# Band attention block: the copy of k, the first transposes and the low-rank rows move

### What is the reference?

```python
xn = (x - mean(x)) / sqrt(var(x) + 1e-5)
q, k, v = split(xn @ W_qkv + b_qkv, 3)
scores = q @ k.T / sqrt(C * ATTN_SPAN)          # C = 128, ATTN_SPAN = 32
scores = scores * band_mask                     # key j seen by queries j .. j+31, no softmax
attn = layer_norm(scores @ v) * ln_w + ln_b
w = int4_quantized(kernel) * w_scale
y = xn @ w + bias + (xn @ a) @ b                # a: 128 x 16, b: 16 x 128
return x + attn + y
```

### What does the change do?

ScalarE instead of DVE copies k with its bias (the same scale and bias, another engine), ahead of q. ScalarE copies the first two transposed tiles ahead of G. TensorE transposes tiles 2 and 3 and multiplies the first half with G straight after the product for wv, ahead of the transpose of `a`, and one `keep_busy` is left out there. `low_rows` grows from 34 to 128 partitions, GpSimd zeroes all of it, and DVE waits for that before it writes the rows of 1/C.

```diff
-        low_rows = sb("low_rows", [SPAN + 2, 2 * C])
+        low_rows = sb("low_rows", [C, 2 * C])
...
-            nc.gpsimd.memset(low_rows[0:SPAN, :], 0.0).then_inc(rows_set, 1)
+            nc.gpsimd.memset(low_rows[:, :], 0.0).then_inc(rows_set, 1)
...
+            def evacuate_k():
+                act.wait_ge(qkvT_done, 1)
+                nc.scalar.activation(qkvT[:, C:2 * C], o_ps[1][:, 0:C], ACT.Identity, scale=float(C),
+                                     bias=bias_col[:, 1:2]).then_inc(kT_ready, 1)
+
...
             bias_column()
             act.dma_start(a_sb[:, :], lora_a).then_inc(a_in, 16)
+            evacuate_k()
             evacuate_q()
             evacuate_v()
+            first_xT(0, tz_ps)
             evacuate_g()
-            first_xT(0, tz_ps)
             first_xT(1, sx_ps)
             first_z(0, tz_ps)
             evacuate_wv()
...
-            def evacuate_k():
-                dve.wait_ge(qkvT_done, 1)
-                dve.wait_ge(bias_ready, 1)
-                nc.vector.tensor_scalar(qkvT[:, C:2 * C], o_ps[1][:, 0:C], float(C), bias_col[:, 1:2], ALU.mult,
-                                        ALU.add).then_inc(kT_ready, 1)
-
...
+            dve.wait_ge(rows_set, 1)
             nc.vector.memset(aT_rows[SPAN:SPAN + 2, :], 1.0 / C).then_inc(rows_set, 1)
...
             moments(5)
-            evacuate_k()
             aggregate(2)
...
             nc.tensor.matmul(o_ps[1][:, 0:C], qkvT[:, 2 * C:3 * C], centre[:, :], start=True, stop=True).then_inc(wv_done, 1)
+            transpose_tiles(sx_ps, HALF, HALF)
+            first_z(0, tz_ps)
             pe.wait_ge(vT_ready, 1)
             pe.wait_ge(a_in, 16)
             nc.tensor.matmul(y_ps[0:RANK, 0:C], a_sb[:, :], centre[:, :], start=True, stop=True).then_inc(aT_done, 1)
-            keep_busy(1, sx_ps)
-            transpose_tiles(sx_ps, HALF, HALF)
-            first_z(0, tz_ps)
             first_z(1, sx_ps)
             transpose_unit(1)
```

### What did one profiled run look like?

How to read it: one execution, slowest core, us unless ns; L and a number is a source line. 1 busy time by engine, 2 the same in 40 slices (tenths; PEclk the granted TensorE clock), 3 DMA queues, 4 the chain that set the end, 5 groups by cost and what they waited for, 6 DMA issues and landing times.

```text
span 52.2 us, 1905 instructions
## 1 busy us (share of the span) xinstructions
PE 46.6 (89%) x717; PEld 38.9 (74%) x717; DVE 39.5 (76%) x175; ACT 27.9 (53%) x111; POOL 40.3 (77%) x71
## 2 busy tenths in 40 slices
PE   2999999899999999999999999999999999997000
PEld 2969986667849958769869849969999999995000
DVE  2877999989999999999910499504995865999700
ACT  0291434757395489995848975794082779000000
POOL 5865879498989799998999998977108999999300
PEclk9999999999999999999999999999999999999999
DMA  0489948960000000000000000000150606019593
GB/s 0 119 249 330 322 105 244 317 183 12 13 0 0 0 0 0 13 13 0 0 0 0 13 0 0 0 13 0 47 154 13 201 0 201 13 44 346 157 345 114
DMA packets 9251, 4.67 MB, mean 89 GB/s; under 512 B 517, under 2 KB 9242, under 8 KB 9242
## 3 DMA queue, kind: packets, MB, share of 16 engines
q1 hardware_dynamic: 8532, 4.20, 27.1%
q10 hardware_dynamic: 710, 0.34, 2.3%
HBM read 2.44 MB, written 2.10 MB: 87 GB/s over the span
## 4 chain that ended last, share of the span: by engine, by line
PE 77%; DVE 8%; issue 3%; ACT 2%; POOL 2%; DVEq 1%; POOLq 0%
PE tz_ps L799 13%; PE o_ps L909 12%; PE tz_ps L784 8%; PE s_ps L807 7%; PE s_ps L872 6%; PE o_ps L773 4%; PE sx_ps L859 4%; DVE att L593 4%; PE y_ps L916 3%; DVE res_out L610 3%; PE sx_ps L872 3%; PE tz_ps L773 2%; PE tz_ps L916 2%; PE o_ps L922 2%; PE sx_ps L773 2%
## 5 line engine op out<-in xcount | busy, mean ns | idle before, releaser
L323 POOL TENSOR_TENSOR att<-att,x_sb 128x512 f32<-128x512 f32 (+1 forms) x9 | 10.2, 1151 | 0.2 <-DVE att L593 0.2
L284 POOL TENSOR_TENSOR rstd<-vareps,minus_half 128x2 f32<-128x2 f32 (+2 forms) x8 | 8.3, 1037 | 2.4 <-DVE vareps L547 2.1
L582 DVE TENSOR_TENSOR sm<-s_ps,mask 128x480 f32<-128x480 f32 (+3 forms) x13 | 6.6, 560 | 3.4 <-PE s_ps L807 3.3
L593 DVE SCALAR_TENSOR_TENSOR att<-o_ps,rstd,lnw_b 128x128 f32<-128x128 f32 x28 | 7.9, 343 | 1.4 <-POOL rstd L308 0.8
L452 ACT ACTIVATE sq_junk<-o_ps 128x128 f32<-128x128 f32 x28 | 7.4, 290 | 2.9 <-PE o_ps L909 2.9
L909 PEld LDWEIGHTS o_ps<-wv_sb,sxT 128*128 128x128 f32 x56 | 7.0, 191 | 1.8 <-issue 1.6
L534 DVE BATCH_NORM_STATS2 stats<-x_sb 128x6 f32<-128x128 f32 x32 | 7.6, 278 | 0.5 <-DMA x_sb<-in_L_attn_x_dram 0.5
L909 PE MATMUL o_ps<-wv_sb,sxT 128*128 128x128 f32 x56 | 7.8, 279 | 0.0
L799 PE MATMUL tz_ps<-xtT,g_sb 128*128 128x512 f32 x14 | 7.7, 628 | 0.1
L299 POOL TENSOR_SCALAR xt<-x_sb,rstd,shift 128x128 f32<-128x128 f32 x15 | 7.3, 496 | 0.5 <-DVE shift L558 0.2
L308 POOL TENSOR_TENSOR rstd<-vareps,minus_half 128x4 f32<-128x4 f32 x6 | 6.2, 1036 | 0.5
(11 more groups left out here) (124 smaller groups left out, 96.5 us busy)
## 6 DMA issues: line engine op xcount, KB each, us to landing
x_sb<-in_L_attn_x_dram SPq DMA_DIRECT2D x7, 256.0 KB, 4.5
out_dram<-res_out SPq DMA_DIRECT2D x7, 256.0 KB, 2.2
x_sb<-in_L_attn_x_dram SPq DMA_DIRECT2D x2, 128.0 KB, 2.6
wqkv_sb<-in_L_attn_W_qkv_dram ACTq DMA_DIRECT2D x1, 128.0 KB, 2.8
out_dram<-res_out SPq DMA_DIRECT2D x1, 128.0 KB, 2.3
out_dram<-res_out ACTq DMA_DIRECT2D x1, 128.0 KB, 2.4
wqkv_sb<-in_L_attn_W_qkv_dram ACTq DMA_DIRECT2D x1, 64.0 KB, 3.1
wf_raw<-in_L_ffn_kernel_dram SPq DMA_DIRECT2D x1, 64.0 KB, 3.5
```

What stands on the lines that cost most here:

```text
L284: nc.gpsimd.tensor_tensor(rstd[:, own], vareps[:, own], minus_half[:, 0:end - first], ALU.pow).then_inc(rstd_ready, 1)
L323: nc.gpsimd.tensor_tensor(att[:, own, :], att[:, own, :], x_sb[:, own, :], ALU.add).then_inc(resid_ready, 1)
L582: nc.vector.tensor_tensor(flat[:, lead + first:lead + end], s_ps[bank][:, first:end], mask[:, :, :].rearrange("p t r -> p (t r)")[:, first ...
L593: last = nc.vector.scalar_tensor_tensor(att[:, t, :], bank[:, k * C:(k + 1) * C], rstd2[:, t:t + 1], lnw_b[:, :], ALU.mult, ALU.mult)
```

### How long did it take before?

| | |
|---|---|
| median of 3 runs | 54.77 us (54.64 to 54.78) |
| the profiled execution: time, span | 54.09 us, 52.2 us |
| busy: TensorE, DVE, GpSimd, ScalarE | 46.6, 39.5, 40.3, 27.9 us |
| granted TensorE clock, mean | 0.999 of full speed |
| chain that ended last: TensorE's share | 77% |
| TensorE's waits over the span | 1.0 us, once, for the ones at the start |

### Did it help?

The edit saved 0.81% of the run time.

The kernel after takes 54.11 us (median of 22 runs), the kernel before beside it 54.58 us (22 runs): a ratio of 0.9919, 95% interval 0.9892 to 0.9946, or 0.44 us less (54.58 x 0.0081). Forecast was 0.35 us less. Some executions run slower by some per cent whatever the kernel, and every ratio here leaves them out. The profiled execution took 53.79 us, span 51.7 us instead of 52.2.

A forecast was written before the change was run, and what follows sets the result against it. The prediction took TensorE to bound the kernel from 1 to 42 us. A gain of 0.40 us at the start, less 0.05 lost to GpSimd and VectorE, gave 54.77 - 0.35 = 54.42 us, between 54.10 and 54.85.

The forecast's parts named there:

- TensorE bounds the kernel up to 42 us, so what is taken from its work there moves the end by as much.: From 1 to 42 us: work removed from TensorE shortens the end equally, unless nearly full VectorE or GpSimd hold it back.
- The padded rows keep the columns of every instruction, and I give them nothing.: At the low-rank rows: padding leaves every instruction's columns unchanged, so it was given no gain.
- The start is worth 0.40 us.: At unit 1's transposes: TensorE ready 0.55 us earlier, tile 7 normed at about 9.56 instead of 9.81, gain 0.40 us.
- taking the copy of k off it: On VectorE at the start: losing this copy frees a 0.25 us slot, and GpSimd's norm of tile 7 follows.
- the filler's price: On TensorE at the start: removing one filler multiplication is worth 0.42 us by the chain.
- 0.05 us will be lost where GpSimd and VectorE are the pace.: Where GpSimd and VectorE are 6.37 and 6.93 of 7.00 us busy: 0.05 us of the 0.40 is taken off.
- The first transposes' copy could hold up G's.: On ScalarE at the start: a late 0.38 us copy delays G's, about 54.97 us; slower by over 0.3% had chance 0.10.

### Why the time came out near the forecast, and the reason did not

The time came out near the forecast, 0.35 us less against 0.44 measured (54.11 us, at the lower end of the stated 54.10 to 54.85). That is luck: the gain was put down to the wrong part of the change. **The main cause is the padding of the low-rank rows from 34 to 128 partitions**, which took 0.39 us out of the two products that form the folded feed-forward weights (low-rank rows, then quantised weights). With the padding alone the kernel ran at 0.9926 of the time before (0.9886 to 0.9965; 0.40 us less); with everything but the padding at 0.9986 (0.9942 to 1.003).

- *"TensorE bounds the kernel up to 42 us, so what is taken from its work there moves the end by as much."* Right from 8 us on; before that the chain of waits of the kernel after lies on the load of `x` and VectorE. In the chain the products for the folded weights went from 0.83 to 0.44 us at about 25 us of the span, and 0.48 us gathered by then became 0.5 us of span.
- *"The padded rows keep the columns of every instruction, and I give them nothing."* This is the step that failed. The instruction's own length did keep: a weight load takes 183 to 186 ns with 34 rows and 190 to 192 ns with 128. What went away are two changes of height, from the 128 rows of the transposes ahead to 34 and back to 128, at 0.20 us each. Repeating the low-rank product directly behind itself cost 0.22 us, the plain pace; putting a 128-row product between the two instead of ahead of them took the same four products from 1.28 to 1.67 us. A height of 64 rows helped nothing (0.83 us for both products), 128 rows did. The sign was in the profile before: 0.41 and 0.42 us for two records each, beside 0.89 us for eight records of the same columns next to them, and an idle 0.17 us on the weight load's side with no releaser but "issue". The Trainium skill, page "TensorEngine Tiling (Array Packing)", section "Key Properties", says "Mode switching requires drain". The 0.20 us for each change fit that if a change of rows is such a switch; no run here shows a drain as such. The Trainium skill, page "TensorE: Matmul & The Clock Gate", section "LDWEIGHTS (loading the stationary operand)", says that a load of 32 rows takes as long as one of 128; the records above agree, but that holds for the load alone.
- *"The start is worth 0.40 us."* Without the filler (a product of ones that nobody reads), TensorE was to be ready for unit 1's transposes at 9.41 instead of 9.96 us, and tile 7, which they need, was to be normed at 9.56 instead of 9.81. Not borne out: with everything changed but the padding, more than 0.32 us is outside the interval, and the mean is 0.08. In the traces of the two kernels those transposes moved from 9.96 to 9.85 us, and even these 0.11 us need not be the edit's alone, since TensorE's pace doubled near 7.8 us in the one trace and near 7.1 us in the other. Three terms were off. First, VectorE: taking the copy of k off it was counted as its slot of 0.25 us, but the aggregation behind it moved only from 6.40 to 6.28, since it has to wait for the moments that ended at 6.24, and the copy had filled part of that wait. So tile 3 was normed 0.11 us earlier, and so was tile 7, at 9.70. Second, the wait: without the filler TensorE stood idle 0.35 us for tile 3, for which the forecast had no term. Third, the filler's price: its 0.42 us in the chain are 0.22 of its own and 0.20 that went with its place, behind the transpose of `a`, a product with 16 columns of weights among products with 128. In the kernel after the second half's product with G stands in that place and takes 0.63 us, the first half's 0.43. So the filler by itself was worth about 0.22 us, an estimate from these steps, and TensorE was ready at 9.82. With the filler put back the kernel took 0.9973 of the time before (0.9936 to 1.001), which leans to a cost of the filler but does not settle it, so the second and third terms rest on the traces alone.
- *"0.05 us will be lost where GpSimd and VectorE are the pace."* No such loss is seen: they were as full as before from 13 to 20 us (6.93 and 6.37 of 7.00 us), and the lead of 0.11 us was 0.09 at 24.3 us.
- *"The first transposes' copy could hold up G's."* It did not: in the kernel after that copy ran from 6.73 to 7.12, and G's began at 7.45.

What stays open is the size of the start's part: between 0.32 us less and 0.16 us more (54.43 x 0.003) by its own comparison. Heights between 64 and 128 rows were not run, so whether any difference in rows costs 0.20 us, or only one that falls to 64 rows or fewer, is open, and so is what TensorE does in that time. How much the copy of k on VectorE costs by itself was not tried.

### What carries over to other kernels?

A product that contracts fewer rows than its neighbours costs more than its columns say: in these runs each change between fp32 products of 128 rows and of 34 or 64 cost 0.20 us on a busy TensorE, so one such product in a row of full ones cost 0.40. Where TensorE sets the time, pad the operands with zeros to the neighbours' height, or put low products next to each other; read the spacing of the weight loads, not the length of the records. And before pricing an instruction that leaves an engine, look at what the next one waits for: a copy that fills another wait is worth less than its slot.

### What did the runs show of the hardware that I had not expected?

- A change of height between a product of 128 rows and one of 34 or 64 cost 0.20 us, in either direction.
- A change of width seems to cost the same, though no run tests it alone: behind a product with 16 columns of weights, products with 128 took 0.20 us more in both kernels (0.42 for 0.22 us, 0.63 for 0.43 us). Not every change costs as much: behind the mixing's products of 64 rows and 64 columns four transposes took 0.59 us in the kernel after, and behind products of 128 rows and columns 0.45 us.
- TensorE's pace at the start differs between executions. Records of 128 columns come at 0.21 us each at first and at 0.11 us later. In the kernel after the step lies near 7.1 us, in a kernel with the same start and unpadded rows between 9.5 and 9.9 us, and unit 1's transposes begin 0.60 us later there (10.45 against 9.85). The granted clock reads 1.00 of full speed in both stretches of both kernels, so it does not show the step. The Trainium skill, page "TensorE: Matmul & The Clock Gate", section "What's actually happening", tells of two clocks, 1.2 and 2.4 GHz; the factor of two between the paces agrees, but no row here shows a lower granted clock in these stretches. One trace of each kernel can therefore mislead on anything in the first 10 us or so.
